# Two-layer cross-attention on one core: stack loads spread over blocks, some transfers and steps moved, the engines' loop written out

**Profiler page.** One profiled execution on the slowest core, in us unless ns is written; L12 is line 12 of the kernel. 1 busy time (PEld: TensorE's weight loads), 2 busy tenths in 40 slices (PEclk: granted clock), 3 DMA queues, 4 the chain that ended last, 5 costly groups with the idle time before them and its releaser, 6 DMA issues.

```text
span 1548.7 us, 18958 instructions
## 1 busy us (share of the span) xinstructions
PE 1377.5 (89%) x5600; PEld 525.1 (34%) x5600; DVE 913.0 (59%) x1078; ACT 923.3 (60%) x1297; POOL 166.3 (11%) x124
## 2 busy tenths in 40 slices
PE   4589889998989999997999899898999989899965
PEld 1233233333334333332433333343333333333322
DVE  3575566665666566665667556565665656673232
ACT  2045656665666566665676666576566656667742
POOL 5011102010101101010110101010010100000000
PEclk9599989999999899998999999999999999999996
DMA  5837454565556356554636555552654644422120
GB/s 152 181 105 136 148 108 137 111 156 120 126 131 128 115 119 149 132 128 110 131 120 136 144 114 134 128 136 94 124 156 110 144 105 98 99 70 77 41 79 14
DMA packets 111426, 183.55 MB, mean 119 GB/s; under 512 B 19040, under 2 KB 24688, under 8 KB 111232
## 3 DMA queue, kind: packets, MB, share of 16 engines
q1 hardware_dynamic: 82432, 130.90, 37.2%
q10 hardware_dynamic: 28928, 51.91, 12.2%
HBM read 121.91 MB, written 60.85 MB: 118 GB/s over the span
## 4 chain that ended last, share of the span: by engine, by line
PE 66%; DMA 11%; DVE 5%; ACT 5%; issue 5%; SPq 2%; ACTq 0%; DVEq 0%
PE att L544 24%; PE spare L440 11%; PE ring L515 7%; PE ring L531 7%; PE spare L448 7%; DMA inv_den<-inv_dram 7%; PE spare L454 5%; DMA inv_dram<-dens 2%; DVE row_max L876 2%; PE spare L491 2%; PE ring L465 2%; DMA shift<-neg_max 2%; ACT probs L589 1%; DVE mean L896 1%; DVE k L866 1%
## 5 line engine op out<-in xcount | busy, mean ns | idle before, releaser
L876 DVE TENSOR_REDUCE row_max<-ring 128x2 f32<-128x1024 f32 x512 | 609.5, 1220 | 324.7 <-PE ring L531 320.4
L589 ACT ACTIVATE probs<-ring 128x1024 f32<-128x1024 f32 x512 | 505.8, 1023 | 186.2 <-PE ring L515 174.9
L544 PE MATMUL att<-probs,values 128*33 128x512 f32 x2048 | 521.3, 614 | 3.2 <-ACT raw L675 1.9
L531 PE MATMUL ring<-k_stack,q_stack 49*128 49x512 f32 x1024 | 233.7, 455 | 21.1 <-ACT probs L589 9.8
L515 PE MATMUL ring<-q_stack,k_stack 51*128 51x512 f32 x1024 | 226.6, 442 | 16.7 <-DVE row_max L876 16.7
L454 PE MATMUL spare<-probs2T,values 128*128 128x512 f32 x256 | 141.9, 685 | 44.2 <-DVE x L963 41.9
L544 PEld LDWEIGHTS att<-probs,values 128*33 128x33 f32 x2048 | 90.5, 111 | 233.6 <-issue 216.0
L515 PEld LDWEIGHTS ring<-q_stack,k_stack 51*128 51x128 f32 x1024 | 99.1, 192 | 144.3 <-issue 82.5
L531 PEld LDWEIGHTS ring<-k_stack,q_stack 49*128 49x128 f32 x1024 | 100.0, 193 | 127.1 <-issue 67.8
L782 POOL TENSOR_TENSOR split_k<-split_k 128x512 fp32r<-128x512 f32 x32 | 40.6, 1269 | 705.2 <-ACT split_k L684 705.2
L675 ACT ACTIVATE raw<-att 128x512 f32<-128x512 f32 x128 | 77.9, 608 | 30.4 <-PE att L544 30.0
(11 more groups left out here) (69 smaller groups left out, 1007.6 us busy)
## 6 DMA issues: line engine op xcount, KB each, us to landing
q_stack<-parts_q SPq DMA_DIRECT2D x192, 128.0 KB, 5.2
k_stack<-parts_k SPq DMA_DIRECT2D x192, 128.0 KB, 8.7
moments_dram<-raw SPq DMA_DIRECT2D x256, 66.0 KB
xs<-x_dram ACTq DMA_DIRECT2D x32, 512.0 KB, 3.8
parts_k<-split_k SPq DMA_DIRECT2D x32, 512.0 KB, 3.7
parts_q<-split_q SPq DMA_DIRECT2D x32, 512.0 KB, 3.1
ctx_v<-ctx_dram ACTq DMA_DIRECT2D x32, 512.0 KB, 3.9
ctx_k<-ctx_dram ACTq DMA_DIRECT2D x16, 512.0 KB, 11.5
```

What stands on the lines that cost most here:

```text
L531: last = nc.tensor.matmul(ps[:, a, :], q_stack[o][rows, h, qb * P:qb * P + P], k_stack[o][rows, h, :], start=True, stop=True)
L544: last = nc.tensor.matmul(att[STRIP * a:STRIP * a + COLS, :], values[p][:, kb, HALF * a + h, :], probs[h % 2][:, kb, a, :], start=(kb == 0 ...
L589: nc.scalar.activation(probs[h % 2][:, kb, :, :], slot("st", b, t), ACT.Exp, scale=SCALE).then_inc(exp_done.sem, 1)
L876: nc.vector.reduce_max(row_max[:, t // 16, :, t % 16], slot("mx", d, t), axis=AX.X).then_inc(max_done.sem, 2)
```

**Timings so far.**

| what | value |
|---|---|
| median time | 1546.93 us |
| profiled execution, time and span | 1550.5 us, 1548.7 us |
| TensorE busy | 1377.5 us, 89% |
| VectorE busy | 913.0 us, 59% |
| ScalarE busy | 923.3 us, 60% |
| mean granted TensorE clock | 0.942 of full speed |
| k stack load, 128 KB, issue to landing | 8.7 us (median) |
| store of k parts, 512 KB, issue to landing | 3.7 us (median) |
| instruction queues | 0.38 MB and 0.35 MB |

**Task.**

```python
# layer 0
q, k, v = Wq @ x + bq, Wk @ ctx + bk, Wv @ ctx + bv        # 16 heads x 16 channels
attn = softmax(where(mask, (q * scale) . k, -inf))          # 512 x 512 a head
mean, ex2 = attn @ v, attn @ (v * v)
std = sqrt(relu(ex2 - mean * mean))
x1 = (masked_instance_norm(x) * std + mean) * mask
# layer 1
q, k, v = Wq1 @ x1 + bq1, Wk1 @ ctx + bk1, Wv1 @ ctx + bv1  # q, k: 32 channels
out = v @ softmax(q . k).T + x1
```

**Modification.** The twelve loads of a stack half were issued together at one block; they are now issued one or two a block over eight or nine blocks. The gather of the moments is cut into three steps a block apart (sums, mean, ex2) with a semaphore for each of the two moments. Many entries of `AT` move, and with them the number of attention units in each block. The hardware loop is gone: all iterations are written out, and the code for loop indices with it.

```diff
-UNITS = (2, 1, 2, 1, 2, 1, 1, 1, 1, 1, 1, 2, 2, 1, 1, 2, 1, 1, 2, 2, 2, 2)
+UNITS = (2, 2, 1, 1, 1, 1, 2, 1, 1, 1, 1, 2, 1, 1, 2, 2, 1, 1, 2, 2, 2, 2)
 AT = {
-    ("k", 0): -55, ("k", 1): -51, ("q", 0): -49, ("q", 1): -47, ("shift", 0): -10, ("shift", 1): 2, ("v", 0): -9,
-    ("v", 1): -8, ("k2", 0): 23, ("v2", 0): 31, ("v2", 1): 32, ("q2", 0): 38, ("s2", 0): 40, ("s2", 1): 42,
-    ("s2", 2): 43, ("s2", 3): 44, ("t2", 0): 47, ("t2", 1): 48, ("o2", 0): 49, ("o2", 1): 51,
+    ("k", 0): -53, ("k", 1): -40, ("q", 0): -49, ("q", 1): -47, ("shift", 0): -8, ("shift", 1): 3, ("v", 0): -7,
+    ("v", 1): -6, ("k2", 0): 24, ("v2", 0): 33, ("v2", 1): 34, ("q2", 0): 40, ("s2", 0): 42, ("s2", 1): 43,
+    ("s2", 2): 44, ("s2", 3): 45, ("t2", 0): 49, ("t2", 1): 50, ("o2", 0): 51, ("o2", 1): 53,
...
-    "load ctx 1": 15, "mask": 24, "x sums 0": 26, "x sums 1": 27, "mean^2": 30, "sqrt": 32, "scale 0": 46,
+    "load ctx 1": 17, "mask": 24, "x sums 0": 26, "x sums 1": 27, "mean^2": 32, "sqrt": 34, "scale 0": 47,
...
-    "invert": 25, "stats": 28, "mean": 28, "ex2": 29, "var": 31, "x scale": 34, "x shift": 35, "x mask": 36,
-    "scale 1": 46,
+    "invert": 26, "stats": 29, "mean": 30, "ex2": 31, "var": 33, "x scale": 36, "x shift": 37, "x mask": 38,
+    "scale 1": 47,
-    "store k": -50, "store q": -46, "stack 0": -32, "stack 1": -18, "shift 0": -9, "shift 1": 3, "gather": 23,
-    "spread inv": 26,
+    "store k": -39, "store q": -46, "shift 0": -7, "shift 1": 4, "gather dens": 24, "gather mean": 25,
+    "gather ex2": 26, "spread inv": 27,
 }
+STACK_LOADS = {0: {-33: 2, -32: 1, -31: 1, -30: 2, -29: 1, -28: 1, -27: 2, -26: 1, -25: 1},
+               1: {-21: 2, -20: 1, -19: 2, -18: 1, -17: 2, -16: 1, -15: 2, -14: 1}}
...
         def iterations(eng, body):
-            for b in range(FIRST, LOOP_FROM):
-                body(b, b % 2)
-            with eng.Fori(LOOP_I, LOOP_I + (LOOP_TO - LOOP_FROM) // 2) as i:
-                body(Looped(i, LOOP_FROM - 2 * LOOP_I), LOOP_FROM % 2)
-                body(Looped(i, LOOP_FROM + 1 - 2 * LOOP_I), (LOOP_FROM + 1) % 2)
-            for b in range(LOOP_TO, LAST + 1):
+            for b in range(FIRST, LAST + 1):
                 body(b, b % 2)
...
-            def load_stack(d, p, half):
+            def load_stack(d, p, half, first, count):
+                if first == 0:
...
+                for load in range(first, first + count):
+                    n, a, j = load // 6, load // 3 % 2, load % 3
...
+                    for half in range(2):
+                        loaded = 0
+                        for when, count in STACK_LOADS[half].items():
+                            d = due(b, m, when)
+                            if d is not None:
+                                load_stack(d, parity(p, when), half, loaded, count)
+                            loaded += count
```

More of the change, by code:

```diff
@@ L28 @@
 BLOCKS = 22
-UNITS = (2, 1, 2, 1, 2, 1, 1, 1, 1, 1, 1, 2, 2, 1, 1, 2, 1, 1, 2, 2, 2, 2)
+UNITS = (2, 2, 1, 1, 1, 1, 2, 1, 1, 1, 1, 2, 1, 1, 2, 2, 1, 1, 2, 2, 2, 2)
 assert len(UNITS) == BLOCKS and sum(UNITS) == STEPS
 AT = {
[3 rows of a table removed]
-    "load q": -52, "load k": -59, "load maskrow 0": -32, "load maskrow 1": -21, "load v": -11, "load x": 22,
-    "load ctx 1": 15, "mask": 24, "x sums 0": 26, "x sums 1": 27, "mean^2": 30, "sqrt": 32, "scale 0": 46,
-    "result": 53,
-    "v^2": -5, "mask x 0": 25, "mask x 1": 25,
-    "invert": 25, "stats": 28, "mean": 28, "ex2": 29, "var": 31, "x scale": 34, "x shift": 35, "x mask": 36,
-    "scale 1": 46,
-    "store k": -50, "store q": -46, "stack 0": -32, "stack 1": -18, "shift 0": -9, "shift 1": 3, "gather": 23,
-    "spread inv": 26,
-}
[3 rows of a table added]
+    "load q": -51, "load k": -58, "load maskrow 0": -32, "load maskrow 1": -21, "load v": -9, "load x": 22,
+    "load ctx 1": 17, "mask": 24, "x sums 0": 26, "x sums 1": 27, "mean^2": 32, "sqrt": 34, "scale 0": 47,
+    "result": 55,
+    "v^2": -4, "mask x 0": 25, "mask x 1": 25,
+    "invert": 26, "stats": 29, "mean": 30, "ex2": 31, "var": 33, "x scale": 36, "x shift": 37, "x mask": 38,
+    "scale 1": 47,
+    "store k": -39, "store q": -46, "shift 0": -7, "shift 1": 4, "gather dens": 24, "gather mean": 25,
+    "gather ex2": 26, "spread inv": 27,
+}
+STACK_LOADS = {0: {-33: 2, -32: 1, -31: 1, -30: 2, -29: 1, -28: 1, -27: 2, -26: 1, -25: 1},
+               1: {-21: 2, -20: 1, -19: 2, -18: 1, -17: 2, -16: 1, -15: 2, -14: 1}}
+assert all(sum(_by.values()) == 4 * len(Q_PARTS) for _by in STACK_LOADS.values())
 BIG = {AT["t2", _n] % BLOCKS: ("t2", -(AT["t2", _n] // BLOCKS), _n) for _n in range(2)}
@@ L66 @@
 assert len(JOBS) % RING == 0 and len(SPARE_JOBS) == 18
-OFFSET = {(_kind, _n): _off for _kind, _off, _n in JOBS}
 _order = [(-1, STEPS - 2), (-1, STEPS - 1)] + [(0, _u) for _u in range(STEPS - 2)]
@@ L73 @@
 FIRST, LAST = -3, B + 1
[L74 to L97, removed]
 def exists(d):
-    return not isinstance(d, int) or 0 <= d < B
+    return 0 <= d < B
 def due(b, t, when):
@@ L124, with job_before @@
 SEQUENCE, SPARE_SEQUENCE = in_order(JOBS), in_order(SPARE_JOBS)
[L125 to L144, removed]
+PLACE = {_job: _i % RING for _i, _job in enumerate(SEQUENCE)}
+def job_before(sequence, places, kind, d, n):
+    at = sequence.index((kind, d, n)) - places
+    return sequence[at] if at >= 0 else None
 def build(nc, x_in, ctx_in, mask_in, wqT, bq, wkT, bk, wvT, bv, w1qT, b1q, w1kT, b1k, w1vT, b1v, out):
@@ L174, in after @@
             def after(self, d, n):
-                return self.sem, (max(d * self.per + n, 0) if isinstance(d, int) else d.times(self.per, n))
+                return self.sem, max(d * self.per + n, 0)
         turns = sem("turns")
@@ L237, in build @@
         moments_out = [Tally(f"moments_out{n}", 16 * HALF) for n in range(2)]
-        moments_in, den_in = Tally("moments_in", 16 * 4), Tally("den_in", 16)
+        mean_in, ex2_in, den_in = Tally("mean_in", 16 * 2), Tally("ex2_in", 16 * 2), Tally("den_in", 16)
         inv_out, inv_in = Tally("inv_out", 16), Tally("inv_in", 16 * CH)
@@ L268, in slot @@
         def slot(kind, d, n):
-            return ring[:, ring_place(kind, d, n)]
+            return ring[:, PLACE[kind, d, n]]
         def iterations(eng, body):
-            for b in range(FIRST, LOOP_FROM):
-                body(b, b % 2)
-            with eng.Fori(LOOP_I, LOOP_I + (LOOP_TO - LOOP_FROM) // 2) as i:
-                body(Looped(i, LOOP_FROM - 2 * LOOP_I), LOOP_FROM % 2)
-                body(Looped(i, LOOP_FROM + 1 - 2 * LOOP_I), (LOOP_FROM + 1) % 2)
-            for b in range(LOOP_TO, LAST + 1):
+            for b in range(FIRST, LAST + 1):
                 body(b, b % 2)
@@ L300, in _ @@
             sp.wait_ge(maskrow_out, 16)
-            def load_stack(d, p, half):
[L303 to L309, removed]
-                here = slice(half * HALF // 2, half * HALF // 2 + HALF // 2)
[L311 to L317, removed]
+            def load_stack(d, p, half, first, count):
+                if first == 0:
+                    sp.wait_ge(*made["st"].after(d - 2, 16 * half + 16))
+                    sp.sem_inc(turns, 1)
+                    sp.wait_ge(*stack_in[half].after(d, 0))
+                    sp.sem_inc(turns, 1)
+                    sp.wait_ge(*parts_out[0].after(d, 32))
+                    sp.sem_inc(turns, 1)
+                    sp.wait_ge(*parts_out[1].after(d, 32))
+                here = slice(half * HALF // 2, half * HALF // 2 + HALF // 2)
+                for load in range(first, first + count):
+                    n, a, j = load // 6, load // 3 % 2, load % 3
+                    stack, part = (q_stack, k_stack)[n][p], (Q_PARTS, K_PARTS)[n][j]
+                    row, ch = STRIP * a + D * j, P * a + P // 2 * half
+                    sp.dma_start(stack[row:row + D, here, :].bitcast(fp32),
+                                 parts_dram[n][p][part, ch:ch + P // 2, :].rearrange("(h d) t -> d h t", d=D))\
+                        .then_inc(stack_in[half].sem, 16)
             def load_shift(d, p, half):
@@ L343, in store_moments @@
                     sp.sem_inc(turns, 1)
-                    sp.wait_ge(*moments_in.after(d - 1, 0))
+                    sp.wait_ge(*mean_in.after(d - 1, 0))
+                    sp.sem_inc(turns, 1)
+                    sp.wait_ge(*ex2_in.after(d - 1, 0))
                     sp.sem_inc(turns, 1)
@@ L349, in store_moments, with gather_dens @@
                         .then_inc(moments_out[j % 2].sem, 16)
-            def gather(d, p):
+            def gather_dens(d, p):
                 sp.wait_ge(*moments_out[0].after(d + 1, 0))
@@ L359, in gather @@
                     .then_inc(den_in.sem, 16)
+            def gather(d, p, dst, n, into):
                 sp.wait_ge(*x_shifted.after(d, 0))
[L361 to L364, removed]
+                for a in range(2):
+                    sp.dma_start(dst[:, a, :], moments_dram[p][HALF * a:HALF * a + HALF, D * n:D * n + D, :])\
```

(30 more changed lines are left out.)

**Forecast.** TensorE, busy 89% of the span, was taken to bound the kernel. 53 us for the first wait and 40 us for the second, low clock included, made 93 us less: 1455 us, 1422 to 1505 us in 8 of 10 cases.

**After the run.** The edit saved 1.4% of the run time.

The changed kernel takes 1523.47 us (median of 4 runs, 1514.37 to 1526.53) against 1546.44 us for the kernel before in the same comparison: ratio 0.986, 95% interval 0.982 to 0.991. It is 1.4% faster; the forecast was 1455 us, in a range of 1422 to 1505 us.

The account below looks back on a forecast made before the run.

Parts of the forecast that it names:

- the second wait: Second output half waits 41.9 us for VectorE's addition; 60% of 42 + 25 us, 40 us, counted as gained.
- the first wait: Second layer's transposes wait 38.0 us for ScalarE's scaling; should go, with some 15 us of low clock.
- the low clock: Matmuls behind both waits run slow; put at 2.5 us an iteration, about 40 us in all, an estimate.
- Spread and product lie three blocks apart instead of two, and the burst of twelve loads is broken up: Reason given for gaining on the wait for VectorE's addition, counted at 40 us with its low clock.
- The store of k: 1 MB store of the k parts, now directly behind the inverses' spread; reason to count only 60% of 42 + 25 us.
- Small new waits counted as nothing: New waits that the changed schedule might make were put at zero in the 93 us sum.
- the stall for the instructions of straight code: Engines stall on unrolled code while the store of k keeps the inverses late: about 1570 us; chance of slower 0.07.

**Why the prediction was wrong.**

**What made the kernel 1.4% faster, and no more.** The change took out one stop of TensorE, the wait of the second layer's transposes for the scaled probabilities (38.0 us, now 7.3). It held on to the other, the wait of the second output half for VectorE's residual addition (41.9 us, now 26.3), because it moved the gathers of mean and ex2, 1 MB, right in front of a small store whose round trip SyncE waits for before it may send the inverse softmax sums. With only these gathers put back one and two blocks, the changed kernel took 0.962 of the time before instead of 0.986, and the second wait fell to 3.4 us. That one detail cost 2.4 points, some 36 us; with the gathers put back the time was 1487 us, which lies in the forecast's range.

**The sum.** I counted 38 us for the first wait, 25 us for the second, 30 us for the low clock behind both, and nothing for new waits: 93 us. In the profiled executions the waits gave 30.7 and 15.6 us, the low clock 0.5 us, and new waits took 22.5 us: 24.3 us, the whole difference of the spans (1548.7 and 1524.4 us).

**The first wait: right.** I counted 38 us of waiting gone with a longer way from scaling to transposes; 30.7 us went, and the other 7.3 us are two waits in the last iteration. In the kernel before, the scaling moved one block earlier and nothing else gave 0.973 (0.964 to 0.982). It seems to be time that counts, not blocks: in the changed kernel the scaling moved one block later cost nothing (0.984), where a 2 us projection stands in the block between.

**The second wait: the step that failed.** "Spread and product lie three blocks apart instead of two, and the burst of twelve loads is broken up", so I counted 40 us for it with its low clock. The longer distance was there: VectorE came to the product 13.5 us after the inverses were ready instead of 10.2 (medians of 16 items). But the way of the inverses to the product grew as much, from 13.6 to 16.9 us, and VectorE's wait for them did not fall (59.8 us in all, now 64.7), for SyncE reaches the spread only when the step in front of it is done. In an item of the changed kernel the inverses were ready at 872.88 us and sent at 879.99; the wait between was for the shift's store, issued at 871.60 behind the gathers. I had read the row of the spread itself and not the transfers that stand in front of it on the queue after the change. Sending the shift's transfer behind the spread was the other cure: 0.975 alone.

The Trainium skill, "DMA: Bandwidth & Descriptors", section "Queues, rings and completion order", says that SP and ACT each own one row of rings and that each DMA engine takes descriptors in ring order. The trace agrees: 32 KB queued behind the gathers took 6.9 us from issue to the reload, and with the gathers sent later the same stores landed in 1.5 us in the median. Whether order in the ring or shared bandwidth holds the store up, no run here separates.

**The store of k, my reason to discount the second wait: wrong.** I feared 1 MB right behind the spread. Moved four blocks on, with the load of k's context two blocks on, the kernel gained nothing, neither with the gathers late (0.992) nor early (0.965 against 0.962). Only together with the shift's transfer behind the spread did the move gain (0.957 against 0.975), and there by waits for the stacks and not by the inverses: VectorE's wait for them was 25.5 us against 24.0.

**The low clock: mis-sized.** I put 40 us on matmuls that run at the lower of the two clock levels behind the waits, and 30 of them into the sum. In the profiled execution TensorE's busy time stayed at 1377 us (1377.5 before). The remaining stop still brings it: four output matmuls took 3.78 us at a granted clock of 0.50 behind a stop of 3.50 us, and 1.98 us at 1.00 without one. Elsewhere busy time did fall: to 1355.8 us with the scaling alone moved, although the second wait rose to 56.2 us there, and to 1355.4 us with the gathers put back. So up to 22 us could be had, and not 30; why the profiled execution of the changed kernel, the longest of four, shows none of it stays open.

**"Small new waits counted as nothing": wrong.** TensorE's wait for row maxima rose by 14.7 us (16.7 to 31.4) and a wait for VectorE's split of the second layer's k came up (7.8 us). They eat nearly three quarters of what the first wait gave. A unit of attention moved into that block, and the mask's conversion moved out of the way, left the row maxima at 30 to 31 us; their cause stays open.

**The rest of the change.** Written-out iterations alone gave 0.992; the stall for the instructions of straight code, my way to a slower kernel, did not come. With the scaling moved as well it was 0.974, and the noise leaves open whether the two gains add. Spreading the stack loads is needed by this schedule: with the gathers early, bursts at the old blocks took 1.010 instead of 0.962. The best of the mends, with the shift's transfer behind the spread and the store and load of k moved, took 1483 us. The forecast of 1455 us was below that too: of the 68 us missing, some 33 are not the gathers; with these put back the two new waits still took 18 us.

**What to carry to other kernels.**

When a change moves transfers about, list what the issuing queue holds in front of each transfer that someone waits for: a step placed blocks earlier is no earlier if the queue first sits in the round trip of another, and a small store right behind 1 MB took 6.9 us here, against 1.5 to 1.7 us without it. Do not put bulk loads right in front of small transfers on a critical chain: here 8 us ahead of the store was enough to bring 0.962, while behind the chain the bulk came late for its own reader (1.023). And of two stops, the worth of taking out one is not its wait alone: list the waits that the new schedule makes, and treat the low clock behind a stop as an estimate of its own, here 0 to 22 us where 30 were counted.

**What the runs showed of the hardware that was not expected.**

Written-out iterations were 0.8% faster than the hardware loop (ratio 0.992, interval 0.989 to 0.995), though no wait of TensorE in the looped kernel is named after the loop. In the two profiled executions it was TensorE's busy time that fell (1377.5 to 1367.7 us), and idle time hardly (171.2 to 168.7).

The landing of the inverses' spread, 512 KB in two transfers, took about as long without the store of k behind it: issued at 805.59 us, it let VectorE go on at 813.38 us (7.8 us) in the kernel with the store moved, against 883.13 to 891.39 us (8.3 us) and 797.58 to 803.55 us (6.0 us) in two items of the changed kernel. What sets it was not found.
